# Weighted sum of an attention stage: which operand TensorE loads and which one moves

## The chip, the cores and the metric

The kernel runs on the 8 cores of one Trainium2 chip. Each core computes 256 of the 2048 rows, with no exchange between cores. The metric is the device time of one execution in microseconds, that of the slowest core.

## The reference

A row block `x` (2048 x 256, f32) passes four stages: a depooling block, a quantized feed-forward, an attention over 1601 keys, and a quantized feed-forward with a depthwise convolution. The change lies in the third:

```python
Q = _split_heads(query, H) * depth ** (-0.5)
k_mem, v_mem = jnp.split(memory, 2, axis=2)
K = _split_heads(k_mem, H)
V = _split_heads(v_mem, H)
logits = jnp.einsum('bhqd,bhkd->bhqk', Q, K) + b[0]
logits = logits + -1e+30 * (1.0 - mask)
weights = jax.nn.softmax(logits, axis=-1)
out = jnp.einsum('bhqk,bhkd->bhqd', weights, V)
```

There are 8 heads of 32 channels. The mask drops a front part of the keys, so a core that sees this in a flag works on the last 512 keys alone; that branch is the one that runs here. The result is added to the rows, and the last feed-forward follows.

## The kernel before, in words

Each core holds two tiles of 128 tokens and a "halo" of 2 neighbouring rows. The program is written by hand for each engine, with semaphores between them; the order of an engine's work is the order of its code.

The attention runs over 17 units: the 8 heads of tile 0, five heads of tile 1, the halo with all heads at once, the other three heads of tile 1 (`units`). `attend` on TensorE is a software pipeline: pass `u` issues the scores of unit `u` (L1366 and L1368: queries loaded, 512 keys moving), the transposes of the softmax weights of unit `u-2` (L1384, four blocks of 128 keys, f32), and the weighted sum of unit `u-3` (`weigh`, L1403). Small pieces of other work are inserted at given passes by the lists `between` and `late`: the query transposes of tile 1 at pass 5 (L1290, L1294), the halo's down projection at pass 10 (L1283), and so on. ScalarE takes the exponential (L593) and copies the transposed weights from PSUM to the tile `ET` (L602). VectorE adds the mask and finds the row minimum of the negated scores (L1066).

In the weighted sum, `ET` holds for each block of 128 keys the weights with keys on partitions and 128 tokens along the row. `V` has keys on partitions and 256 channels, 32 per head. Before, the 32 columns of `V` are the loaded operand and the 128 columns of `ET` move; the sum comes out by channels, 32 partitions for each head. So it has to be turned once a tile: VectorE copies it to SBUF (`weighted`, L947, tile `attT`), TensorE turns it back by two transposes (`weighted_rows`, L1308), and VectorE scales it by the reciprocal sums (`third`, L938) and adds the rows (L942). For tile 0 this lies inside the pipeline at passes 11 to 13, for tile 1 behind its end. The halo's weighted sum (L1399) already has the turned weights loaded and 256 columns of values moving.

Every f32 matmul of the code appears in the trace as two loads and two matmuls, a transpose as one of each; a unit's four blocks are therefore eight pairs on L1403 and four on L1384.

Of the kernel before, what the change touches and what calls it, by code (L numbers as in the profile page):

```python
# [7 lines left out]
P = 128  # L8
# [23 lines left out]
S, D, KEYS, DC, H = 2048, 256, 1601, 512, 1024  # L32
DH = D // HEADS
# [7 lines left out]
DK, HK = D // P, H // P  # L41
# [37 lines left out]
def build(nc, T, out_d):  # L79
    held = ExitStack()  # L80
    with held:
# [7 lines left out]
        def shared(*shape, dt=F32):  # L89

            size = int(np.prod(shape))
            words = (size * {F32: 4, BF16: 2}[dt] + 31) // 32 * 8
            a = arena[:, at[0]:at[0] + words]
            at[0] += words
            assert at[0] <= ARENA, at
            if dt is not F32:
                a = a.bitcast(dt)
            a = a[:, 0:size]
            names = "abc"[:len(shape)]
            sizes = {n: w for n, w in zip(names[:-1], shape[:-1])}  # L100
            return a.rearrange(f"p ({' '.join(names)}) -> p {' '.join(names)}", **sizes)
# [3 lines left out]
        def bank(i, n=1):  # L105
            return banks[:, i, :] if n == 1 else banks[:, i:i + n, :]
# [15 lines left out]
        ident = sb("ident", P)[:, :]  # L122
# [98 lines left out]
        Sc_tail, Ex_tail = shared(2, LIVE_TAIL * P), shared(2, LIVE_TAIL * P)  # L221
        ET = shared(2, LIVE_TAIL, P)
        zq = shared(NT, D)
        attT, att, atth = shared(DK, P), shared(D), shared(D)
        UNITS = TILES * HEADS + 1
        mn, mnc = sb("mn", UNITS), sb("mnc", UNITS, (KT + 3) // 4)
        esum, resum = sb("esum", UNITS), sb("resum", UNITS)
        X3 = X1


        bn4, mv4, r4 = sb("bn4", NT, 6), sb("mv4", NT, 2), sb("r4", NT)
# [4 lines left out]
        am4, rc4, sc4, dq4 = (sb(n, NT) for n in ("am4", "rc4", "sc4", "dq4"))  # L236
        wq4e = sb("wq4e", 1)
        q4, q4T = sb("q4", NT, D, dt=BF16), sb("q4T", DK, COLS, dt=BF16)
        undo = sb("undo", COLS)
# [13 lines left out]
        def semaphores(names):  # L253
# [6 lines left out]
        sem = semaphores("plug1 var rstd v_step a_step g_step set0 cum_ps onehots bm_ps bm cnt_ps E1 Dm_ps Dm ssq U z0 z0T_ps zT0 WinT "  # L260
                         "out_ps X1 XB X1b q1 q1T_ps q1T dq1 up_ps hp gl nmean gvar r2 w2h sc2 t2 q2 q2T_ps q2T "
                         "down_ps X2 wabs wsum_ps wrec wround wround_last w16 idx mcol mcol_ps flag maskneg Kh Km Kl K_ps Kab Kab_v zq Qm Ql Q_ps QA QB QT_ps QT halo_q QH "
                         "s_ps Sc Ex ET_ps ET pv_ps att attT attT_ps halo_ps X3 q4 q4T_ps q4T dq4 undo_ps undo h_ps hh cv0 cv1 tap cv2_even cv2_odd sl row_ps "
                         "sc5 t5 q5 q5T_ps q5T down5_ps Y att_v rest_mask")

        block = held.enter_context(nc.Block())
# [385 lines left out]
        def _(dve):  # L652
# [3 lines left out]
            def step(inst):  # L656

                inst.then_inc(sem["v_step"], 1)
                steps[0] += 1
# [261 lines left out]
            def inverted(t):  # L921

                for a, b in spans(t):
                    step(V_.reciprocal(resum[:, a:b], esum[:, a:b]))
# [6 lines left out]
            def third(t):  # L931

                h = 0
                dve.wait_ge(sem["attT_ps"], t + 1)
                settled()
                for a, b in spans(t):
                    mine = slice(h * DH, (h + b - a) * DH)
                    step(V_.tensor_tensor(att[:, mine].rearrange("p (h d) -> p h d", d=DH), bank(PV_BANK[t])[:, D:2 * D][:, mine].rearrange("p (h d) -> p h d", d=DH),  # L938
                                          resum[:, a:b].unsqueeze(2).broadcast_to([P, b - a, DH]), ALU.mult))
                    h += b - a  # L940
                settled()
                V_.tensor_tensor(X3[:, t, :], att[:, :], X2[:, t, :], ALU.add).then_inc(sem["X3"], 1)  # L942

            def weighted(t):

                dve.wait_ge(sem["att"], (1, 3)[t])
                V_.tensor_copy(attT[:, :, :], bank(PV_BANK[t])[:, 0:D].rearrange("p (k n) -> p k n", k=DK)).then_inc(sem["attT"], 1)  # L947

            def spans(t):

# [70 lines left out]
            def last_tiles():  # L1021

                last_rows([0], 12)
                halo_weighted()
                halo_third()
                row_stats(HALO, 2)
                weighted(1)
                inverted(1)
                third(1)
                row_stats(1, 3)  # L1030
                step(V_.bn_aggr(mv4[0:2, HALO, :], bn4[0:2, HALO, :]))
                settled()
                step(V_.bn_aggr(mv4[:, 1, :], bn4[:, 1, :]))
                settled()
                V_.tensor_scalar(r4[:, 1:NT], mv4[:, 1:NT, 1], EPS, None, ALU.add).then_inc(sem["var"], 1)  # L1035
                last_rows([HALO, 1], 13)

            def scores(nkt, kt0):
                cs = chunks(nkt)
                Sc, mask = (Sc_tail, masktail) if nkt == LIVE_TAIL else (Sc_all, maskneg)  # L1040


                between = [(1, lambda: second(1)), (1, lambda: row_norm(1, X2, "X2", 2, bn3, mv3, r3)), (2, lambda: queries(1)), (3, lambda: query_parts(1)),
                           (4, lambda: quantized2(HALO)), (6, lambda: queries_turned(1)), (10, lambda: second(HALO)), (10, lambda: row_norm(HALO, X2, "X2", 3, bn3, mv3, r3)),
                           (8, lambda: weight_clip(2)), (14, lambda: weight_clip(3)), (11, lambda: queries(HALO)), (12, halo_queries)]

                late = [(11, lambda: weighted(0)), (12, lambda: inverted(0)), (13, lambda: third(0)), (13, lambda: row_norm(0, X3, "X3", 1, bn4, mv4, r4))]
                dve.wait_ge(sem["maskneg"], 1)
                if nkt == KT:
                    for _, piece in between:  # L1050
                        piece()
                    between = []
                    dve.wait_ge(sem["rest_mask"], 2)
                made = [0]
                for u, (h, t) in enumerate(us):
                    n = 2 * HEADS if h is None else P
                    for at_u, piece in between + late:
                        if at_u == u:
                            piece()
                    if u >= 2:  # L1060
                        dve.wait_ge(sem["Ex"], u - 1)
                    for c, (a, b) in enumerate(cs):
                        i = u * len(cs) + c
                        dve.wait_ge(sem["s_ps"], i + 1)
                        low = mn[0:n, u:u + 1] if len(cs) == 1 else mnc[0:n, u, c:c + 1]
                        V_.tensor_tensor_reduce(Sc[0:n, u % 2, a * P:b * P], bank(i % 2)[0:n, 0:(b - a) * P], mask[0:n, a * P:b * P],  # L1066
                                                1.0, 3.0e38, ALU.add, ALU.min, low).then_inc(sem["Sc" if len(cs) == 1 else "att_v"], 1)
                    if len(cs) > 1:
                        made[0] += len(cs)
                        dve.wait_ge(sem["att_v"], made[0])  # L1070
                        V_.tensor_reduce(mn[0:n, u:u + 1], mnc[0:n, u, :], AX.X, ALU.min).then_inc(sem["Sc"], 1)
                last_tiles()
# [61 lines left out]
        def _(pe):  # L1134
# [166 lines left out]
                    last = TR(bank(3)[:, 2 * k:2 * k + 2], zq[0:2, HALO, k * P:(k + 1) * P], ident[0:2, 0:2])  # L1301
                last.then_inc(sem["halo_q"], 1)

            def weighted_rows(t):

                pe.wait_ge(sem["attT"], t + 1)
                for k in range(DK):
                    last = TR(bank(PV_BANK[t])[:, D + k * P:D + (k + 1) * P], attT[:, k, :], ident)  # L1308
                last.then_inc(sem["attT_ps"], 1)

            def halo_rows():

                pe.wait_ge(sem["halo_ps"], 1)
# [15 lines left out]
            def attend(nkt, kt0):  # L1329
# [2 lines left out]

                between = [(2, lambda: pe.wait_ge(sem["wrec"], 4)),
                           (5, lambda: query_parts(1)), (7, lambda: turned2(HALO)), (10, lambda: down(HALO)), (12, halo_queries)]
                late = [(12, lambda: weighted_rows(0)), (19, halo_rows)]
                if nkt == KT:
                    for _, piece in between:
                        piece()
# [50 lines left out]
                def weigh(u, c):  # L1389
                    h, t = us[u]  # L1390
                    n = 2 * HEADS if h is None else P
                    a, b = cs[c]
                    i = u * ng + c
                    pe.wait_ge(sem["ET"], i + 1)
                    for j in range(a, b):
                        v = Vrest[:, kt0 + j, :] if kt0 + j < TAIL else V[:, kt0 + j - TAIL, :]
                        first, final = j == 0, j == nkt - 1
                        if h is None:
                            last = M(bank(3)[0:n, 0:D], ET[:, i % 2, j - a, 0:n], v, start=first, stop=final)  # L1399
                        else:  # L1400

                            o = bank(PV_BANK[t])[h % 4 * DH:(h % 4 + 1) * DH, h // 4 * P:(h // 4 + 1) * P]
                            last = M(o, v[:, h * DH:(h + 1) * DH], ET[:, i % 2, j - a, :], start=first, stop=final)  # L1403
                    last.then_inc(sem["pv_ps"], 1)
                for u in range(len(us) + 3):
                    for at_u, piece in between + late:
# [13 lines left out]
            def to_the_end(nkt, kt0):  # L1420
                attend(nkt, kt0)

                def last_turned(i, t):
# [7 lines left out]
                    for k in range(DK):  # L1431
                        last = TR(bank16(Q4_BANK[t])[:, k * n:(k + 1) * n], q4[0:n, t, k * P:(k + 1) * P], ident16[0:n, 0:n])
                    last.then_inc(sem["q4T_ps"], 1)
                weighted_rows(1)
                for i, t in enumerate((0, HALO, 1)):
                    last_turned(i, t)
                pe.wait_ge(sem["q4T"], NT)
# [72 lines left out]
```

## Time and profile before

| | |
|---|---|
| median of 3 runs | 152.45 us (152.39 to 152.89) |
| the profiled execution's own time | 152.07 us |
| its span, core 0, the slowest | 150.3 us (cores 149.2 to 150.3) |
| TensorE matmul busy | 94.9 us, 63% |
| VectorE busy | 98.7 us, 66% |
| ScalarE busy | 77.7 us, 52% |
| mean granted TensorE clock, core 0 | 0.773 of full speed |

The page gives for each engine its busy time and the idle time before each group of instructions, with what ended it; the chain of waits tells which work ended last at each moment. The granted clock has two levels, 1.0 (2.4 GHz) and 0.5 (1.2 GHz). The profiled execution took 0.38 us less than the median.

### The profile page before, as it was taken

How to read it: one execution, taken by the hardware profiler on the slowest of the kernel's cores; microseconds unless marked ns; L12 is line 12 of the kernel's file. 1: busy time of each engine (PE TensorE's matmuls, PEld its weight loads, DVE VectorE, ACT ScalarE, POOL GpSimd, SP SyncE). 2: the span in 40 equal slices, each digit the busy share in tenths (PEclk: the TensorE clock that was granted, in tenths of full speed). 3: DMA queues.
4: the chain of work that ended last, by engine and by line, in shares of the span. 5: the costliest groups of instructions: out<-in, count | busy, mean ns of one | idle time of the engine just before them, and what ended most of it. 6: DMA issues, size and time to landing. Idle time of an engine off the chain costs nothing.

```text
span 150.3 us, 1869 instructions; the slowest of 8 cores (149.2 to 150.3 us)
## 1 busy us (share of the span) xinstructions
PE 94.9 (63%) x580; PEld 59.0 (39%) x586; DVE 98.7 (66%) x269; ACT 77.7 (52%) x140; POOL 42.8 (28%) x64
## 2 busy tenths in 40 slices
PE   0138579934494102565799999899999338635291
PEld 0125155433322102244156667574647135213270
DVE  0766525399789898558797464768471783989911
ACT  0006256269933997985257756455546104573640
POOL 6005913001198525965360000101000011651000
PEclk9999999965559955555559999999999955555558
DMA  3889436998996100000000000000000000000002
GB/s 86 164 153 186 104 136 153 245 209 246 386 278 236 37 0 0 0 0 7 0 0 0 0 7 0 0 0 0 4 0 0 0 0 0 0 2 0 0 11 79
DMA packets 7711, 10.25 MB, mean 68 GB/s; under 512 B 1408, under 2 KB 6272, under 8 KB 7696
## 3 DMA queue, kind: packets, MB, share of 16 engines
q1 hardware_dynamic: 5792, 8.54, 21.0%
q10 hardware_dynamic: 1712, 0.94, 3.2%
q0 software_dynamic: 192, 0.59, 1.0%
q8 instruction: 7, 0.11, 0.3%
q14 instruction: 8, 0.07, 0.2%
HBM read 9.81 MB, written 0.26 MB: 67 GB/s over the span
## 4 chain that ended last, share of the span: by engine, by line
PE 37%; DVE 29%; DMA 12%; POOL 8%; issue 8%; ACT 4%; DVEq 0%; PEldq 0%; POOLq 0%; ACTq 0%
PE banks L1403 11%; PE banks L1384 7%; DMA arena<-in_ctx,idx 5%; DMA Krow<-in_k 5%; PE banks L1368 4%; DVE arena L825 3%; PE banks L1366 3%; POOL rc L366 2%; PE banks L1464 2%; DVE arena L1091 2%; POOL arena L412 2%; DMA lens_i<-in_lens 2%; DVE W L754 2%; DVE arena L1083 2%; ACT arena L638 2%
## 5 line engine op out<-in xcount | busy, mean ns | idle before, releaser
L1066 DVE CUSTOM_DVE_ANT_0 arena<-banks,masktail 128x512 f32<-128x512 f32 (+1 forms) x17 | 11.7, 687 | 10.5 <-PE banks L1368 10.0
L1403 PE MATMUL banks<-arena,V 128*32 128x128 f32 x128 | 17.6, 283 | 0.0
L602 ACT ACTIVATE arena<-banks 128x512 f32<-128x512 f32 (+1 forms) x17 | 9.7, 572 | 14.1 <-PE banks L1384 14.1
L366 POOL TENSOR_TENSOR rc<-r,halfpow 128x1 f32<-128x1 f32 (+3 forms) x6 | 5.3, 880 | 38.5 <-DVE r L1035 16.6
L593 ACT ACTIVATE arena<-arena,mn 128x512 f32<-128x512 f32 (+1 forms) x17 | 12.2, 718 | 7.1 <-DVE mn L1066 7.1
L1403 PEld LDWEIGHTS banks<-arena,V 128*32 128x32 f32 x128 | 13.1, 113 | 3.2 <-issue 3.0
L1384 PE MATMUL banks<-ident,arena 128*128 128x128 f32 (+1 forms) x68 | 11.8, 299 | 0.3 <-PE banks L1399 0.3
L1384 PEld LDWEIGHTS banks<-ident,arena 128*128 128x128 f32 (+1 forms) x68 | 7.6, 149 | 5.4 <-ACT arena L593 3.9
L1368 PE MATMUL banks<-KB,QB 64*128 64x512 bf16 x16 | 7.1, 441 | 2.5 <-ACT QA L559 1.2
L384 POOL TENSOR_SCALAR staged<-staged,wrec 128x2048 f32<-128x2048 f32 x3 | 5.9, 1970 | 9.1 <-DVE wrec L745 9.1
L1273 PE MATMUL banks<-ident,q 128*128 128x128 bf16 (+1 forms) x24 | 2.4, 260 | 8.5 <-DVE q L864 8.5
L471 ACT ACTIVATE W<-staged 128x2048 bf16<-128x2048 f32 x4 | 7.6, 1894 | 0.0
L366 POOL TENSOR_TENSOR rp<-r,halfpow 128x1 f32<-128x1 f32 (+1 forms) x3 | 1.6, 541 | 20.0 <-DVE r L880 20.0
L482 ACT ACT_TABLE_LOAD x1 | 1.3, 1283 | 11.6 <-issue 11.6
L1444 PE MATMUL banks<-ident,arena 128*128 128x128 f32 x16 | 4.5, 434 | 4.1 <-ACT arena L635 4.1
L638 ACT ACTIVATE arena<-arena,convb,convw 128x256 f32<-128x256 f32 x8 | 4.7, 598 | 4.3 <-DVE arena L1083 4.1
L1283 PE MATMUL banks<-W,q2T 128*128 128x256 bf16 (+1 forms) x24 | 4.8, 365 | 2.4 <-ACT q2T L555 2.4
L538 ACT ACTIVATE arena<-arena 128x512 f32<-128x512 f32 (+1 forms) x6 | 3.7, 624 | 4.7 <-DVE arena L825 4.7
L369 POOL DMA_INDIRECT arena<-in_ctx,idx x3 | 3.1, 1038 | 9.9 <-DVE idx L716 9.3
L1273 PEld LDWEIGHTS banks<-ident,q 128*128 128x128 bf16 (+1 forms) x24 | 1.8, 124 | 9.3 <-DVE q L864 9.1
L1366 PE MATMUL banks<-KA,QA 128*128 128x512 bf16 x11 | 4.9, 448 | 0.8 <-issue 0.8
L1263 PE MATMUL banks<-W,q1T 128*128 128x512 bf16 (+1 forms) x11 | 4.6, 589 | 1.1 <-DVE wrec L745 1.1
(231 smaller groups left out, 252.7 us busy)
## 6 DMA issues: line engine op xcount, KB each, us to landing
staged<-in_w SPq DMA_DIRECT2D x4, 1024.0 KB, 16.5
Krow<-in_k SPq DMA_DIRECT2D x1, 512.0 KB, 7.5
row_h<-in_b SPq DMA_DIRECT2D x1, 512.0 KB, 12.6
row_h<-in_ln_g SPq DMA_DIRECT2D x1, 512.0 KB, 13.0
row_h<-in_ln_b SPq DMA_DIRECT2D x1, 512.0 KB, 16.2
V<-in_v SPq DMA_DIRECT2D x1, 512.0 KB, 17.1
KTtail<-in_kT SPq DMA_DIRECT2D x1, 512.0 KB, 17.0
X<-in_x SPq DMA_DIRECT2D x1, 384.0 KB, 5.6
```

The lines of the kernel that those rows point to most:

```text
L366: g.tensor_tensor(out, var, halfpow[0:out.shape[0], 0:out.shape[1]], ALU.pow).then_inc(sem["rstd"], 1)
L384: g.tensor_scalar(Wst[i], Wst[i], wrec[:, i:i + 1], ROUND, ALU.mult, ALU.add).then_inc(sem["wround_last"], 1)
L471: A.activation(W16[i][:, :], Wst[i][:, :], ACT.Abs, accum_out=asum[:, i:i + 1]).then_inc(sem["wabs"], 1)
L593: A.activation(Ex[0:n, u % 2, :], Sc[0:n, u % 2, :], ACT.Exp, bias=mn[0:n, u:u + 1], scale=-1.0, accum_out=esum[0:n, u:u + 1]).then_inc(se ...
L602: A.activation(ET[:, i % 2, 0:b - a, 0:n], bank(4 + i % 2)[:, 0:(b - a) * P].rearrange("p (a n) -> p a n", n=P)[:, :, 0:n], ACT.Copy).then ...
L638: A.activation(cv0[:, c, :], hh[:, c, 1:1 + ROWS], ACT.Identity, bias=convb[:, c:c + 1], scale=convw[:, c, 1:2]).then_inc(sem["cv0"], 1)
L1066: V_.tensor_tensor_reduce(Sc[0:n, u % 2, a * P:b * P], bank(i % 2)[0:n, 0:(b - a) * P], mask[0:n, a * P:b * P], 1.0, 3.0e38, ALU.add, ALU. ...
L1283: last = M(psD[t][0:n, :], q2T[:, t, k, 0:n], w0bT[:, k, :], start=k == 0, stop=k == HK - 1)
L1366: M(o, QA[:, t, h, :], KA[:, h, :], start=True, stop=False)
L1368: last = M(o, QB[r, t, h // 2, :], KB[r, h // 2, :], start=False, stop=True)
L1384: last = TR(bank(4 + i % 2)[:, (j - a) * P:(j - a) * P + n], Ex[0:n, u % 2, j * P:(j + 1) * P], ident[0:n, 0:n])
L1403: last = M(o, v[:, h * DH:(h + 1) * DH], ET[:, i % 2, j - a, :], start=first, stop=final)
```

## The change

The operands of the weighted sum change places: the 128 x 128 block of `ET` is loaded and the 32 columns of values move. The sum comes out with tokens on partitions, each head in its own 32 columns of the same PSUM bank. With that the turning falls away: `weighted` (a VectorE copy) and `weighted_rows` (two transposes) are removed for both tiles, with the tile `attT` and the semaphores `attT` and `attT_ps`; `third` now waits on `att` and reads the first 256 columns of the bank.

```diff
             def third(t):
 
                 h = 0
-                dve.wait_ge(sem["attT_ps"], t + 1)
+                dve.wait_ge(sem["att"], (1, 3)[t])
                 settled()
...
-            def weighted(t):
-
-                dve.wait_ge(sem["att"], (1, 3)[t])
-                V_.tensor_copy(attT[:, :, :], bank(PV_BANK[t])[:, 0:D].rearrange("p (k n) -> p k n", k=DK)).then_inc(sem["attT"], 1)
...
                 halo_third()
                 row_stats(HALO, 2)
-                weighted(1)
                 inverted(1)
                 third(1)
...
-                late = [(11, lambda: weighted(0)), (12, lambda: inverted(0)), (13, lambda: third(0)), (13, lambda: row_norm(0, X3, "X3", 1, bn4, mv4, r4))]
+                late = [(12, lambda: inverted(0)), (13, lambda: third(0)), (13, lambda: row_norm(0, X3, "X3", 1, bn4, mv4, r4))]
...
-            def weighted_rows(t):
-
-                pe.wait_ge(sem["attT"], t + 1)
-                for k in range(DK):
-                    last = TR(bank(PV_BANK[t])[:, D + k * P:D + (k + 1) * P], attT[:, k, :], ident)
-                last.then_inc(sem["attT_ps"], 1)
...
-                late = [(12, lambda: weighted_rows(0)), (19, halo_rows)]
+                late = [(19, halo_rows)]
...
-                            o = bank(PV_BANK[t])[h % 4 * DH:(h % 4 + 1) * DH, h // 4 * P:(h // 4 + 1) * P]
-                            last = M(o, v[:, h * DH:(h + 1) * DH], ET[:, i % 2, j - a, :], start=first, stop=final)
+                            o = bank(PV_BANK[t])[:, h * DH:(h + 1) * DH]
+                            last = M(o, ET[:, i % 2, j - a, :], v[:, h * DH:(h + 1) * DH], start=first, stop=final)
...
-                weighted_rows(1)
```

TensorE's order at passes 11 to 13 of the pipeline, before (the sizes are columns loaded x columns moving; `arena` is the shared scratch in which `ET` and the softmax weights lie):

```order
L1403 MATMUL banks<-arena,V 32x128 x4
L1301 MATMUL banks<-ident,arena 128x2 x2
L1308 MATMUL banks<-ident,arena 128x128 x2
L1366 MATMUL banks<-KA,QA 128x512
L1368 MATMUL banks<-KB,QB 128x512
L1384 MATMUL banks<-ident,arena 128x128 x4
L1403 MATMUL banks<-arena,V 32x128 x4
L1362 MATMUL banks<-KTtail,QH 16x512 x2
```

and with the change (the line numbers of the changed file are lower by 13 here):

```order
L1390 MATMUL banks<-V,arena 128x32 x4
L1295 MATMUL banks<-ident,arena 128x2 x2
L1353 MATMUL banks<-KA,QA 128x512
L1355 MATMUL banks<-KB,QB 128x512
L1371 MATMUL banks<-ident,arena 128x128 x4
L1390 MATMUL banks<-V,arena 128x32 x4
L1349 MATMUL banks<-KTtail,QH 16x512 x2
```

The number of weighted-sum matmuls is the same, their shape goes from 32x128 to 128x32, and the two transposes of tile 0 are gone; nothing else has moved.

VectorE's order behind the last unit, before:

```order
L966 TENSOR_TENSOR X<-banks,XB 2x256
L929 BN_STATS bn<-X 2x6
L947 COPY arena<-banks 128x256
L924 RECIPROCAL resum<-esum 128x5
L924 RECIPROCAL resum<-esum 128x3
L938 TENSOR_TENSOR arena<-banks,resum 128x160
```

and with the change:

```order
L961 TENSOR_TENSOR X<-banks,XB 2x256
L929 BN_STATS bn<-X 2x6
L924 RECIPROCAL resum<-esum 128x5
L924 RECIPROCAL resum<-esum 128x3
L938 TENSOR_TENSOR arena<-banks,resum 128x160
```

The copy is gone, and the reciprocals now stand ahead of the wait for the last weighted sum.

## Rows read from the trace of the kernel before

**Rows 1.** The page, parts 1 and 2: engines, and the granted clock in 40 slices

```profile
PE 94.9 (63%) x580; PEld 59.0 (39%) x586; DVE 98.7 (66%) x269; ACT 77.7 (52%) x140; POOL 42.8 (28%) x64
...
PEclk9999999965559955555559999999999955555558
```

**Rows 2.** The page, part 4: the chain of waits by engine

```profile
PE 37%; DVE 29%; DMA 12%; POOL 8%; issue 8%; ACT 4%; DVEq 0%; PEldq 0%; POOLq 0%; ACTq 0%
```

**Rows 3.** Busy time in five stretches, core 0; the clock follows POOL

```profile
core 0: us, PE busy (x) PEld busy (x) DVE busy (x) ACT busy (x) POOL busy (x), PEclk, DMA share, GB/s
71.30:75.75 4.45, 3.63 (x9) 1.31 (x10) 3.33 (x13) 0.97 (x3) 1.94 (x4) 0.50 0.00 0
75.75:79.24 3.49, 3.49 (x14) 1.94 (x13) 3.38 (x7) 2.06 (x6) 1.80 (x1) 0.50 0.00 0
84.60:86.85 2.25, 2.25 (x15) 1.40 (x14) 0.70 (x2) 2.22 (x5) 0.00 (x0) 1.00 0.01 4
117.00:120.20 3.20, 0.77 (x6) 0.59 (x6) 2.33 (x10) 0.56 (x2) 0.22 (x1) 1.00 0.00 0
125.30:136.90 11.60, 7.20 (x28) 4.04 (x28) 9.61 (x21) 6.26 (x12) 6.04 (x8) 0.50 0.00 1
```

**Rows 4.** The chain in order of time, core 0: start us, us, what

```profile
72.97 0.82 issue
...
74.38 0.54 PE banks L1368
74.91 1.04 PE banks L1384 x4
...
77.96 1.63 PE banks L1403 x8
79.60 0.32 PE banks L1366
79.92 0.32 PE banks L1368
80.24 0.59 PE banks L1384 x4
80.83 0.99 PE banks L1403 x8
81.82 0.55 PE banks L1290 x8
...
99.30 0.37 PE banks L1308 x2
...
101.78 1.30 PE banks L1362 x3
...
117.05 0.44 DVE arena L947
...
118.00 0.50 DVE arena L938 x2
```

**Rows 5.** What VectorE waited for in a pass (timeline around 85 us)

```profile
85.86 0.69 DVE L1066 CUSTOM_DVE_ANT_0 arena<-banks,masktail 128x512 f32<-128x512 f32 x1 [1.55 <-PE banks L1368]
```

**Rows 6.** Groups by shape on TensorE: busy us, mean ns of one

```profile
L1403 PE MATMUL banks<-arena,V 128*32 128x128 f32 x128 | 17.6, 283 | 0.0
...
L1283 PE MATMUL banks<-W,q2T 128*2 128x256 bf16 x8 | 1.0, 272 | 0.0
```

**Rows 7.** Timeline: f32 loads of 128 columns, core 1 at 2.4 GHz

```profile
27.55 0.30 PEld L1167 LDWEIGHTS banks<-asum,ones 128*128 128x128 f32 x2 [0.22 <-DVE flag L769]
27.77 0.52 PEld L1207 LDWEIGHTS banks<-arena 128*128 128x128 f32 x3
```

**Rows 8.** Timeline: f32 loads of 128 columns, core 0 at 1.2 GHz

```profile
122.76 0.92 PEld L1428 LDWEIGHTS banks<-ident,dq 2*128 2x128 f32 x4 [4.63 <-DVE dq L673]
```

**Rows 9.** Timeline: f32 transposes with 2 and with 16 columns moving, core 0

```profile
99.02 0.28 PE L1301 MATMUL banks<-ident,arena 2*128 2x2 f32 x2
...
107.45 0.42 PE L1384 MATMUL banks<-ident,arena 16*128 16x16 f32 x4
```

More of the change, by code:

```diff
@@ L223, in build @@
         zq = shared(NT, D)
-        attT, att, atth = shared(DK, P), shared(D), shared(D)
+        att, atth = shared(D), shared(D)
         UNITS = TILES * HEADS + 1
@@ L262, in build @@
                          "down_ps X2 wabs wsum_ps wrec wround wround_last w16 idx mcol mcol_ps flag maskneg Kh Km Kl K_ps Kab Kab_v zq Qm Ql Q_ps QA QB QT_ps QT halo_q QH "
-                         "s_ps Sc Ex ET_ps ET pv_ps att attT attT_ps halo_ps X3 q4 q4T_ps q4T dq4 undo_ps undo h_ps hh cv0 cv1 tap cv2_even cv2_odd sl row_ps "
+                         "s_ps Sc Ex ET_ps ET pv_ps att halo_ps X3 q4 q4T_ps q4T dq4 undo_ps undo h_ps hh cv0 cv1 tap cv2_even cv2_odd sl row_ps "
                          "sc5 t5 q5 q5T_ps q5T down5_ps Y att_v rest_mask")
@@ L937, in third @@
                     mine = slice(h * DH, (h + b - a) * DH)
-                    step(V_.tensor_tensor(att[:, mine].rearrange("p (h d) -> p h d", d=DH), bank(PV_BANK[t])[:, D:2 * D][:, mine].rearrange("p (h d) -> p h d", d=DH),
+                    step(V_.tensor_tensor(att[:, mine].rearrange("p (h d) -> p h d", d=DH), bank(PV_BANK[t])[:, mine].rearrange("p (h d) -> p h d", d=DH),
                                           resum[:, a:b].unsqueeze(2).broadcast_to([P, b - a, DH]), ALU.mult))
```

## Prediction

> **What bounds the kernel now.** I read the page first. No engine is full: TensorE's matmuls take 63% of the span, VectorE 66% [rows 1], so shares decide nothing, and the chain of waits comes next. TensorE holds the largest share of it, 37% [rows 2]. In order of time the chain then shows where: from the first weighted sum at 77.96 us on, it runs through TensorE, group after group, to the last weighted sum at 117 us [rows 4]. A settled pass is scores 0.32 + 0.32, transposes 0.59, weighted sum 0.99, in all 2.22 us, and in it TensorE never stops: 2.25 busy of 2.25 us [rows 3]. VectorE waits 1.55 us of a pass for the scores [rows 5], and its work in that stretch is 0.70 us [rows 3]. So here a microsecond of TensorE is a microsecond of the kernel, and nobody else has a claim.
>
> Then the clock, which the slices show [rows 1] and the table of stretches dates [rows 3]. The attention begins at 1.2 GHz. From 71.30 to 75.75 TensorE works with pauses, among them 0.82 us with no releaser [rows 4], and stays at 1.2. From 75.75 to 79.24 the first weighted sum joins the scores and transposes, matmul follows matmul without a pause, and behind that stretch stands 2.4 GHz. It holds until TensorE has had 0.77 us of work in 3.20 us (117.00 to 120.20), then falls to 1.2. In the last feed-forward TensorE is busy 7.20 of 11.60 us and gets 1.2 GHz. The reader should see that the fast clock of the attention was brought on with the weighted sum's moving columns in the stretch, and that is what this change takes away.
>
> **The change, part by part.** *The pairs.* There are 128 pairs on the line of the weighted sum [rows 6], 8 in each of 16 units. At present 128 columns move in each. Eight pairs last 0.99 us at 2.4 GHz, of which I put 0.12 down to the first load and the change-over, so a pair takes 0.109 us; this is the moving side. With 32 columns it becomes a quarter, 0.027 us, or 0.055 us at 1.2 GHz. The load grows from 32 to 128 columns of f32. At 2.4 GHz two take 27.77 - 27.55 = 0.22 us until the third starts, so 0.11 us each [rows 7]; at 1.2 GHz four take 0.92 us [rows 8], 0.23 each or a little less, as the last is counted to its end. I take 0.22, twice the fast one. The pair is now bound by its load, and there is hardly anything left to win: 0.11 where 0.109 stood.
>
> The Trainium skill, TensorE: Matmul & The Clock Gate, section LDWEIGHTS (loading the stationary operand), speaks against the change in the same way: the load's time follows its columns, not its rows, at 1.2 columns a nanosecond, so 27 ns become 107 ns. By it the sum at 2.4 GHz would be as above, but the passes at 1.2 GHz would cost no more in loads than at 2.4; rows 8 show twice as much, and the measurement decides.
>
> Does a load lie behind the preceding matmul? The trace has no f32 pair of this shape. Bounds: hidden, 0.11; in series, 0.11 + 0.027 = 0.137. Two transposes with 2 moving columns take 0.28 us, four with 16 take 0.42 [rows 9]; per further pair 0.07, with eight times the columns. I take hidden, and keep the other end.
>
> *At 2.4 GHz* the weighted sum then costs 8 x 0.11 + 0.03 + 0.09 = 1.00 us against 0.99: +0.2 us in 16 units, +3.4 at the other end (8 x 0.027 = 0.21 a unit).
>
> *The turning.* Tile 0's two transposes stand on the chain with 0.37 us [rows 4] and go. Its copy on VectorE is covered by that engine's wait of 1.55 us and costs nothing either way; were VectorE the bound, it would be worth the 0.44 us of its twin. Behind the last unit the chain goes from the copy's start at 117.05 to the scaling's start at 118.00 [rows 4]: 0.95 us, which goes whole, since the scaling may start on the semaphore that the copy waited for, and the reciprocals now stand ahead of it. Together -1.3 us. No DMA, no queue and no work of ScalarE or POOL moves; ScalarE's copies of the turned weights stay, as does the halo's sum.
>
> *The clock.* Here I choose. A pass at 1.2 GHz has scores 0.54 + 0.54 and transposes 1.04 [rows 4], then eight loads of 0.22, 0.05 for the last stream and 0.1 for the change-over, 1.9: in all 4.02 us. In nearly half of it the array is being loaded with little moving. No stretch of the trace consists of bare loads, so it does not tell whether they bring the fast clock as moving columns do. Between the stretch that brought it (75.75) and those that didn't (71.30, 125.30), a pass whose moving operands pause for almost half its time is nearer to the latter. I take it that the clock stays at 1.2 until something dense comes along. That is the halo's score unit at pass 13: three of its four matmuls take 1.30 us at 2.4 GHz [rows 4], so four run some 3.4 us at 1.2, back to back, with transposes behind them.
>
> The Trainium skill, same page, Part 1: The HAM clock gate, says that the slow clock is the default and that sustained activity of the array lifts it. By it the time hangs on whether loading counts as activity; the trace agrees with the rise after 75.75 to 79.24.
>
> The sum, against the profiled execution's 152.07 us:
> - Pass 3's weighted sum, which before ran partly at 2.4 GHz: 1.9 - 1.63 = +0.3.
> - Passes 4 to 12, nine at 1.2 instead of 2.4 GHz: 9 x (4.02 - 2.22) = +16.2.
> - Pieces that double in them: query transposes, 8 in 0.55 [rows 4] and 4 more, +0.8; the halo's down projection, 1.0 [rows 6], +0.9; the halo's scores, 1.73, +1.7.
> - From pass 13 on, 2.4 GHz. At least once it should fall again, as moving columns are scarcer; I put one pass for that, +1.8.
> - The turning, -1.3.
>
> 152.07 + 0.3 + 16.2 + 3.4 + 1.8 - 1.3 = 172.5 us. The median of the runs lies 0.38 above the profiled one; against terms of this size I leave that aside and forecast **172.5 us**. Its own range is 165 to 180: down to the rise at pass 10, up to loads in series (9 passes x 8 x 0.05 = 3.6, and a rise or a fall that costs two more passes).
>
> **The rivals.**
> *Faster: the loads keep the clock up.* If the array's loading counts like moving columns, passes without a pause bring 2.4 GHz at pass 4 as now; the place is the first weighted sum, and the point that decides is the granted clock around 80 us. Then 152.07 - 1.3 + 0.2 = 151.0, with the median's 0.38 **151.3 us**. For it: TensorE is never without an instruction in a pass. Against it: rows 8 lie in a stretch at 1.2, though a short one, and loads never were all there was. 0.20.
>
> *The clock stays, but load and stream run in series.* 152.07 - 1.3 + 3.4 = **154.2 us**. Against it rows 9. 0.08.
>
> *The clock comes early.* The query transposes at pass 5 or the down projection at pass 10 are dense pieces as well. Rising behind pass 5: 0.3 + 2 x 1.8 + 0.8 - 1.3, **155.5 us**. Behind pass 10: 0.3 + 7 x 1.8 + 0.8 + 0.9 - 1.3, **165.4 us**. The time is that of the slowest core, so all eight would have to be early. 0.12.
>
> That the change does not do what it says I exclude: the order shows 32x128 become 128x32 and the turning gone.
>
> **How the numbers follow.** Forecast 0.60, early clock 0.12, series at full clock 0.08, faster 0.20. The range reaches from the series case, 154, to the upper end of the forecast, 180, and leaves out the faster rival, which is the 0.20. It is wide because one unknown, the clock, is worth 20 us. About 0.3% can be told from no change, here 0.5 us. Faster by more: the rival at 151.3, 0.19, since its lower part could end within the bound; within it: 0.03, from there and from the low end of the series case; slower: 0.78.
>
> **What would show it.** Right: the weighted sum's loads at about 0.11 us at 2.4 GHz and 0.22 at 1.2, its matmuls one load apart; the granted clock at 0.5 through passes 4 to 12 and up behind the halo's scores; passes of about 4 us; neither copy nor transposes behind the last unit, and about 1 us less there. Wrong: 2.4 GHz from 80 us on (the faster rival, or 154 if pairs are 0.137 apart); a fast clock from pass 6 on; or passes in which VectorE or ScalarE, not TensorE, ends the waits.

## The result and the profile after

The changed kernel takes **165.19 us** (median of 4 runs, 164.32 to 165.91) against 152.42 us beside it: ratio 1.082, 95% interval 1.077 to 1.088. The profiled execution took 164.32 us, its span is 162.5 us on core 4. Ratios here and below compare fast runs alone; where a form has none (bursts ahead of pass 4, 64 columns), most of its runs count as slow, because in them some cores get the fast clock late, and the median is that of all its runs.

The page of the changed kernel, parts 1, 2 and 4, answering [rows 1] and [rows 2]:

```profile
PE 108.5 (67%) x582; PEld 71.6 (44%) x582; DVE 98.1 (60%) x267; ACT 77.6 (48%) x140; POOL 43.6 (27%) x64
...
PEclk9999999985895555555555555555599955675558
...
PE 51%; DVE 26%; POOL 9%; issue 6%; ACT 3%; DMA 2%; DVEq 0%; PEldq 0%; POOLq 0%; ACTq 0%
```

TensorE's share of the chain went from 37% to 51%, VectorE and ScalarE are busy as before. In the clock's slices the row of nines over the attention is now a row of fives. The stretches of core 4 date it (columns as in [rows 3]):

```profile
74.40:78.16 3.76, 3.76 (x16) 2.65 (x14) 3.65 (x8) 2.31 (x6) 1.81 (x1) 0.50 0.00 0
78.16:81.72 3.56, 3.56 (x17) 2.77 (x16) 2.40 (x8) 2.24 (x6) 0.00 (x0) 0.50 0.00 0
82.99:101.10 18.11, 18.11 (x79) 13.60 (x77) 5.67 (x13) 7.48 (x17) 0.00 (x0) 0.50 0.01 1
...
114.62:117.70 3.08, 3.08 (x6) 0.44 (x6) 0.00 (x0) 0.00 (x0) 0.55 (x1) 0.60 0.00 0
119.10:121.03 1.93, 1.93 (x16) 1.47 (x14) 1.87 (x4) 1.11 (x3) 0.00 (x0) 1.00 0.04 8
```

The first line is the stretch with the first weighted sum: TensorE is busy 3.76 of 3.76 us, as it was in 3.49 of 3.49 us before [rows 3], but now 1.2 GHz goes on behind it. From there TensorE works with hardly a pause (0.29 us at 106.66), 18.11 of 18.11 us in one stretch, and is granted 1.2 GHz all the while. 2.4 GHz comes in the stretch of 3.08 us in which the halo's score matmuls run. The chain of core 4 in order of time gives the prices, to be set beside [rows 4]:

```profile
78.16 0.43 PE banks L1353
78.59 0.54 PE banks L1355
79.13 1.04 PE banks L1371 x4
80.17 1.55 PE banks L1390 x8
81.72 0.85 PE banks L1284 x8
82.57 0.43 PE banks L1288 x4
...
101.18 1.80 PE banks L1277 x8
...
114.62 3.08 PE banks L1349 x4
...
119.10 0.21 PE banks L1353
119.32 0.32 PE banks L1355
119.64 0.58 PE banks L1371 x4
120.22 0.81 PE banks L1390 x8
...
129.42 1.02 PE banks L1390 x8
...
130.56 0.50 DVE arena L938 x2
```

A pass at 1.2 GHz takes 0.43 + 0.54 + 1.04 + 1.55 = 3.56 us, one at 2.4 GHz 1.92; before it was 2.22 at 2.4 GHz. Behind the last weighted sum the scaling (L938) starts after 0.12 us; the copy and the transposes are gone.

The eight cores do not get the fast clock at the same place. In this execution only cores 0 and 4, the slowest two, stay at 1.2 GHz until the halo's scores. On cores 1, 2, 5, 6 and 7 the clock rises behind the halo's down projection at pass 10: the weighted sum that starts there at about 105.3 to 105.6 us takes 0.82 to 0.83 us instead of 1.56. Cores 1 and 2 fall to 1.2 GHz again two passes later. Core 3 rises behind the query transposes of pass 5, the rival "the clock comes early":

```profile
core 3: 150.0 us, clock 0.772
core 4: 162.5 us, clock 0.692
```

The chain of core 3:

```profile
82.21 0.85 PE banks L1284 x8
83.06 0.43 PE banks L1288 x4
...
84.45 0.88 PE banks L1371 x4
85.33 0.81 PE banks L1390 x8
```

The transposes at 84.45 end faster than they began, the next weighted sum takes 0.81 instead of 1.55 us. The same program is 12.5 us shorter on a core whose clock is up at pass 5 and not at pass 13. The metric is the slowest core, so this core's luck is worth nothing. In the four executions 2 of 32 core spans are as short as that (150.0 and 151.2 us); the others lie between 157.1 and 164.1.

### The profile page after: what moved, and what is told of

Read it like the earlier page. It is cut to its first block, busy times and chain, and to the rows that moved or that the text cites. A ratio compares the mean times of both kernels' runs of the same rounds, so it can differ in the third digit from the quotient of the medians.

```text
span 162.5 us, 1865 instructions; the slowest of 8 cores (150.0 to 162.5 us)
## 1 busy us (share of the span) xinstructions
PE 108.5 (67%) x582; PEld 71.6 (44%) x582; DVE 98.1 (60%) x267; ACT 77.6 (48%) x140; POOL 43.6 (27%) x64
## 4 chain that ended last, share of the span: by engine, by line
PE 51%; DVE 26%; POOL 9%; issue 6%; ACT 3%; DMA 2%; DVEq 0%; PEldq 0%; POOLq 0%; ACTq 0%
PE banks L1390 13%; PE banks L1371 9%; PE banks L1355 5%; PE banks L1353 4%; PE banks L1186 3%; DVE arena L825 3%; PE banks L1201 2%; POOL rc L366 2%; DVE arena L1085 2%; DMA lens_i<-in_lens 2%; PE banks L1349 2%; POOL arena L369 2%; PE banks L1450 2%; POOL arena L412 2%; DVE W L754 2%
## 5 line engine op out<-in xcount | busy, mean ns | idle before, releaser
L1390 PEld LDWEIGHTS banks<-V,arena 128*128 128x128 f32 x128 | 24.1, 280 | 0.5 <-issue 0.4
L1390 PE MATMUL banks<-V,arena 128*128 128x32 f32 x128 | 23.6, 341 | 0.0
L1371 PE MATMUL banks<-ident,arena 128*128 128x128 f32 (+1 forms) x68 | 15.9, 375 | 0.3 <-PE banks L1386 0.3
L1371 PEld LDWEIGHTS banks<-ident,arena 128*128 128x128 f32 (+1 forms) x68 | 10.3, 190 | 7.5 <-issue 5.2
L1353 PE MATMUL banks<-KA,QA 128*128 128x512 bf16 x16 | 9.1, 567 | 1.8 <-issue 0.8
L1355 PE MATMUL banks<-KB,QB 64*128 64x512 bf16 x16 | 9.0, 563 | 0.0
L1430 PE MATMUL banks<-ident,arena 128*128 128x128 f32 x16 | 4.0, 398 | 4.8 <-ACT arena L635 4.8
L1277 PE MATMUL banks<-W,q2T 128*128 128x256 bf16 (+1 forms) x24 | 5.6, 414 | 2.4 <-ACT q2T L555 2.4
L1430 PEld LDWEIGHTS banks<-ident,arena 128*128 128x128 f32 x16 | 2.6, 198 | 6.1 <-ACT arena L635 6.1
## 6 DMA issues: line engine op xcount, KB each, us to landing
staged<-in_w SPq DMA_DIRECT2D x4, 1024.0 KB, 16.2
row_h<-in_ln_b SPq DMA_DIRECT2D x1, 512.0 KB, 12.1
```

The source lines that it names most:

```text
L1353: M(o, QA[:, t, h, :], KA[:, h, :], start=True, stop=False)
L1355: last = M(o, QB[r, t, h // 2, :], KB[r, h // 2, :], start=False, stop=True)
L1371: last = TR(bank(4 + i % 2)[:, (j - a) * P:(j - a) * P + n], Ex[0:n, u % 2, j * P:(j + 1) * P], ident[0:n, 0:n])
L1390: last = M(o, ET[:, i % 2, j - a, :], v[:, h * DH:(h + 1) * DH], start=first, stop=final)
L1430: last = TR(o, sl[:, c, i * P:(i + 1) * P], ident)
```

## The experiments

The theory: the loads hide behind one another and cost little; the time is lost because a pass whose weighted sum moves 32 columns doesn't bring 2.4 GHz. The rivals: the loads keep the clock down or cost the time themselves; and in the other direction, loads count for the clock as moving columns do.

**One tile at a time.** Tile 0 keeps the old weighted sum with its turning and tile 1 gets the new one (`hyb_new1`, of which the cut below shows a part), or the reverse (`hyb_new0`):

```diff
+                        elif t == 1:
+                            o = bank(PV_BANK[t])[:, h * DH:(h + 1) * DH]
+                            last = M(o, ET[:, i % 2, j - a, :], v[:, h * DH:(h + 1) * DH], start=first, stop=final)
                         else:
...
-                weighted(1)
...
-                weighted_rows(1)
```

> Tile 0's weighted sums as before (128 columns moving, turned afterwards), tile 1's as in the change. Clock theory (the change loses because its passes do not bring 2.4 GHz): the clock rises near 79 us as before, tile 1's eight passes run in about 1.93 us where 2.22 stood (8 x -0.28 = -2.2), and the turning behind the last unit goes (-0.95): about 149.3 us, 148.5 to 150.5; if the clock falls again within tile 1, up to 153. Rival (a load of 128 columns simply costs more, whatever the clock): half of the change's loss of 12.8 us, about 158.

> Tile 0's weighted sums as in the change, tile 1's as before. Clock theory: passes 4 to 10 stay at 1.2 GHz, 7 x (3.55 - 2.22) = +9.3, the pieces in them +2.5, -0.4 for tile 0's turning; the clock rises at pass 10 or 11, when 128 columns move again: about 163, 160 to 166, nearly all of the change's loss with half of its edit. Rival (loads cost more at any clock): half of the loss, about 158.

Measured: 150.18 us for the new form in tile 1, ratio 0.988 (0.983 to 0.993), and 166.01 us for the new form in tile 0, ratio 1.092 (1.086 to 1.098). Both have the same eight units of the new form. In the first the clock stands at 1.00 on every core by 83 us. In the second one core of eight (150.4 us) rises at pass 5; of the others (158.8 to 164.0 us) four rise behind the down projection of pass 10, two in pass 11, the first with 128 moving columns again, and one in the halo's scores. The loads as such cannot be the price: where the clock is up already, the new form gains, some 0.9 of the 2.0 us by the turning behind the last unit. What counts is which form the first passes have.

**A burst ahead of pass 4**, with many moving columns and few loads, or the reverse. Six bf16 matmuls of 128 loaded and 512 moving columns, or six f32 matmuls of 128 loaded and one moving column, into a bank that holds nothing at that point:

```diff
+                def filler():
+                    for _ in range(6):
+                        M(bank(6), KA[:, 0, 0:P], KA[:, 0, :], start=True, stop=True)
...
+                        M(bank(6)[:, 0:1], KTtail[:, 0, 0:P], KTtail[:, 1, 0:1], start=True, stop=True)
```

> The change, with six additional matmuls ahead of pass 4 that move 512 bf16 columns each and whose result nobody reads. Clock theory: they cost 6 x 0.43 = 2.6 us at 1.2 GHz, the clock stands at 2.4 behind them, and the passes run in 1.93 us: about 152.4 - 1.3 - 14 x 0.28 + 2.6 + 1.3 (pass 3 at 1.2) = 151, 148 to 155 (the upper part if some cores fall back to 1.2 once). Rival (loads cost more at any clock): 165.2 + 2.6 = about 168.

> The change, with six additional f32 matmuls ahead of pass 4 that load 128 columns twice each and move one column; nobody reads the result. They fill the same time as the six of the other filler, 12 x 0.21 = 2.6 us at 1.2 GHz. If only moving columns bring the fast clock: it stays at 0.5 until the halo's scores, 165.2 + 2.6 = 167.8, 166 to 169. Rival (the loading of the array counts as well): the clock rises behind them and the time is near that of the moving filler, about 151.

Measured: 164.48 us with moving columns (6 runs, 163.19 to 165.34) and 166.8 us with loads (166.42 to 174.22). My 151 for the first was a miss: I had left out that all eight cores must rise. In the profiled execution six cores did, behind the burst, and took 148.1 to 150.8 us; core 4 (162.7) and core 7 (160.9) did not. With loads no core rose behind the burst; five rose between 87 and 91 us, behind the query transposes, where in the change one had. That is no accident of one execution: over all six, 27 of 48 core spans are below 155 us with the burst of loads (34 with the burst of moving columns), against 2 of 32 in the change. What in the burst helped these cores is not shown: it loads, and it also moves all that follows by 2.5 us.

**The same loads, more columns.** The cleanest separation leaves the loaded side and the number of pairs alone and moves the 32 columns of values two or four times; the copies land in columns that later heads overwrite, or that nobody reads:

```diff
-                            o = bank(PV_BANK[t])[:, h * DH:(h + 1) * DH]
-                            last = M(o, ET[:, i % 2, j - a, :], v[:, h * DH:(h + 1) * DH], start=first, stop=final)
+                            w = 4
+                            o = bank(PV_BANK[t])[:, h * DH:(h + w) * DH].rearrange("p (w d) -> p w d", d=DH)
+                            last = M(o, ET[:, i % 2, j - a, :], v[:, h * DH:(h + 1) * DH].unsqueeze(1).broadcast_to([P, w, DH]), start=first, stop=final)
```

> The change with four copies of the 32 value columns moving (128 columns, three quarters of them junk that later heads overwrite); the loaded side and the number of pairs stay as in the change. Theory (the clock follows the moving columns): 2.4 GHz from about 80 us on every core, as before the change, and 151.0 us (150 to 152.5): 152.2 without the turning's 1.3, pairs 0.11 apart. Rival (it is the loaded 128 columns of f32 that keep the clock down, whatever moves): clock at 0.5 until the halo's scores, 163 to 167.

> The change with two copies of the value columns moving (64). At 1.2 GHz the pair is still bound by its load, so a pass lasts as long as in the change (3.56 us), with twice the moving columns of the sum in it. Theory (moving columns decide): between the change and the 128-column form: more cores rise behind pass 3 to 5 than the one of eight in the change, slowest core 152 to 166, 160 taken. Rival (loads decide): as the change, 165.

Measured with 128 columns: **149.74 us**, ratio 0.9825 (0.9788 to 0.9862), a little below the range expected; a second time, on another chip, 149.80 us, ratio 0.982 (0.977 to 0.986). With 64 columns: 159.14 us, from 151.53 to 159.95, the cores of one execution between 145.3 and 157.5 us; two of them stayed at 1.2 GHz until about 104 and 105 us, five rose between 82 and 88 us and one at 77.

The chain of core 5 in the 64-column form, a pass at 1.2 GHz:

```profile
78.50 0.43 PE banks L1353
78.92 0.54 PE banks L1355
79.46 1.04 PE banks L1371 x4
80.50 1.60 PE banks L1391 x8
```

The reader should see 1.60 us where 32 columns took 1.55: the pass is nearly as long, the loads are the same, only the moving columns are doubled, and six cores of eight now rise early instead of one. Over all executions 26 of 32 core spans are below 151 us (five to eight in each, all eight in the execution of 151.53 us), against 2 of 32 below 155 us in the change. With four copies every core rises by 80 us. So with loads and pairs unchanged the moving columns decide where the clock rises, and the loads as the cause of the loss are out: the 128-column form has the change's loads, does four times the streaming and is 15 us faster.

**How much of the fast form is needed.** Four copies for the first four or two heads alone, one copy after that (`w = 4 if t == 0 and h < 4 else 1`, and `h < 2`):

> 128 columns moving for heads 0 to 3 of tile 0 only, 32 for the other 12 units. Theory: the first wide passes bring 2.4 GHz by about 80 us, and narrow passes of 1.93 us without a pause hold it: 152.2 - 1.3 (turning) - 12 x 0.28 = 147.5 us (146.5 to 149.5). Rival (narrow passes can't hold the clock that long either): it falls in the narrow passes and the time is 153 to 160.

> 128 columns moving for heads 0 and 1 of tile 0 only. Theory: on core 0 of before 2.4 GHz stood behind the first weighted sum, so two wide passes should do on every core: 152.2 - 1.3 - 14 x 0.28 = 147.0 us (146 to 149). Rival (two passes are too few on some core, and the slowest core keeps the time): a core at 0.5 until the halo's scores, 160 to 165.

Measured: 150.08 us, ratio 0.983 (0.980 to 0.987), and 150.42 us, ratio 0.984 (0.980 to 0.988). All cores rise by 80 us in both, two wide units are enough. But the time is above the 147.5 and 147.0 expected, for two reasons. One is a term of mine: I had counted 0.28 us per narrow pass as gain over the wide one, and most of that gain the wide form has too (0.89 against 0.81 us for the weighted sum, 2.01 against 1.93 for a pass). The other is the rival: core 0 of the first form falls to 1.2 GHz for 3.4 us next to the halo's weighted sum, and core 4 of the second at the same place:

```profile
106.42 0.32 PE banks L1355
106.73 1.04 PE banks L1371 x4
107.77 3.02 PE banks L1386 x8
```

The halo's sum (L1386) takes 1.84 us at 2.4 GHz; core 0 has a span of 147.9 us, the seven others 145.0 to 146.7. So wide units went back in beside the halo, with seven narrow ones between:

```diff
+                            w = 1 if (h >= 4 if t == 0 else h < 3) else 4
```

> 128 columns moving for heads 0 to 3 of tile 0 (as in the last look) and again for heads 3 to 7 of tile 1, next to the halo's unit; 32 for the seven units between. Theory (in the two forms with narrow units to the end, one core of eight fell to 1.2 GHz at 106.7 us because the narrow sums stood beside the halo's 16 moving columns): no core falls before 112 us, and 149.2 us (148.5 to 149.9): 149.74 of the form with 128 columns everywhere, less 7 x 0.08 (0.81 against 0.89 us a weighted sum). Rival (the narrow units in the middle already cost the clock): a core falls near 107 us again, 150.1 to 150.4 as the forms with two or four wide units.

> 128 columns moving in all units, once more, on the same chip: 149.7 us (149.2 to 150.2), ratio to before 0.982; with the run beside it this says whether the seven narrow units between are worth anything. Rival (the first look at it was lucky in where the clock rose): above 150.5.

Measured: 149.49 us, ratio 0.978 (0.974 to 0.983), beside the 149.80 of the form with 128 columns throughout. In the profiled execution no core falls before 115 us any more, as expected. The difference of 0.3 us between the two is within their intervals: that the narrow units are worth anything is not shown.

**Bare loads for longer**: 24 f32 matmuls with one moving column, in the change ahead of pass 4 and in the 128-column form ahead of pass 7 (there into another column of the bank).

```diff
+                    for _ in range(24):
+                        M(bank(6)[:, 0:1], KTtail[:, 0, 0:P], KTtail[:, 1, 0:1], start=True, stop=True)
```

> The change with 24 f32 matmuls of 128 loaded and 1 moving column ahead of pass 4: some 10 us of bare loads (12 loads took 2.51 us). What they compute is not used. Theory (loads alone don't bring 2.4 GHz): the granted clock is 0.5 on all cores through the whole stretch and the weighted sum behind it; time 165.2 + 10 = 175, and 165 to 177 where cores rise behind the query transposes. Rival (loads count as activity): 2.4 GHz on every core within the stretch, which then takes 6 to 8 us, and passes of 1.93 us from there: 152 + 3 to 5, 155 to 158.

> 128 columns moving in all units, and the same 24 matmuls of bare loads ahead of pass 7, where that form has 2.4 GHz on every core. Theory (loads alone don't hold 2.4 GHz either): the clock falls to 0.5 during or right behind the 5 us of loads and comes back with the wide passes; 149.7 + 5.2 for the loads + 2 to 4 for a pass or two at 1.2 GHz, 157 to 160. Rival (loads hold it): the clock stays at 1.0 from 80 us on, 149.7 + 5.2 = 155.

Measured: 175.92 us (175.12 to 176.06) and 159.34 us, ratio 1.046 (1.036 to 1.056). The first, core 2, as stretch and as chain:

```profile
79.00:88.00 9.00, 8.86 (x42) 8.80 (x43) 0.45 (x1) 0.70 (x2) 0.00 (x0) 0.50 0.00 0
```

```profile
77.67 10.19 PE banks L1325 x48
```

48 loads in 10.19 us, 0.21 each, and 0.50 throughout, on this core and on the other seven. In the second form 2.4 GHz stood before the loads; the stretches of its core 2 with the loads (84.90 to 93.04 us), and after them:

```profile
83.00:88.00 5.00, 5.00 (x47) 4.79 (x46) 0.70 (x2) 2.20 (x6) 0.00 (x0) 0.93 0.02 5
88.00:96.00 8.00, 7.62 (x35) 7.13 (x37) 1.83 (x3) 0.90 (x2) 0.00 (x0) 0.50 0.00 0
100.00:108.00 8.00, 7.44 (x54) 5.53 (x54) 4.43 (x17) 4.01 (x9) 0.54 (x1) 1.00 0.01 2
```

The clock falls in the midst of the loads, on all eight cores (between 87.3 and 90.3 us), though TensorE is busy 5.00 of 5.00 us, and is back once the wide passes run. In these two runs loads alone neither brought 2.4 GHz nor held it. They do not settle what the short burst of loads did.

## Why the prediction was right, and where its terms were off

Sign and cause were as forecast: pairs spaced by hidden loads, a clock that stays at 1.2 GHz, nothing left behind the last unit. The place, 1.2 GHz from pass 4 to pass 12 and the rise in the halo's scores, is that of the two slowest cores alone, and it is the slowest that makes the time; five cores rose at pass 10 and one at pass 5. The forecast of 172.5 us is 7.3 above the median, and that lies in two terms of the sum. On core 4 against core 0 of before:

| term | forecast | measured |
|---|---|---|
| pass 3's weighted sum | +0.3 | 1.54 - 1.63 = -0.1 |
| passes 4 to 12 | 9 x (4.02 - 2.22) = +16.2 | 9 x (3.56 - 2.22) = +12.1 |
| query transposes, halo's down projection, halo's scores | +3.4 | 0.51 + 1.36 + 1.67 = +3.5 |
| from the halo's transposes (pass 13) to the last weighted sum | +1.8 | 12.74 - 13.86 = -1.1 |
| turning | -1.3 | -0.37 - 0.94 = -1.3 |
| small pauses and scores behind inserted pieces | 0 | +0.8 |
| sum | +20.4 | +13.9 |

The executions differ by 164.32 - 152.07 = 12.3 us; the other 1.6 lie outside the attention. Most of it is the start: core 4 began its first weighted sum at 76.62 us, core 0 of before at 77.96 [rows 4], and the change touches nothing ahead of that.

- **The weighted sum at 1.2 GHz was mis-sized**, 1.9 for 1.55, and with it the pass, 4.02 for 3.56. The price of a load, 0.22, was near: the eight loads of a weighted sum start 0.21 us apart (79.75 to 81.25 us). But the first starts 0.42 us ahead of the weighted sum's place on the chain (80.17), behind the transposes, so seven stand on the chain and not eight, and the 0.1 for the change-over is not there. The scores that follow cost 0.43 instead of 0.54.
- **The weighted sum at 2.4 GHz was mis-sized** for the same reason, 1.00 for 0.81, and with it the later passes: I expected +0.01 a pass and measured 1.92 against 2.22. The later fall of the clock that I had put at +1.8 did not come on core 4 before its last weighted sum (on core 3 it did, at 108.96 us). The faster rival's 151.3 was too high for the same reason, as the forms with the clock up show.
- **The inserted pieces** came out by luck. The query transposes cost 0.51 for the 0.8 forecast, the down projection 1.36 for 0.9: I had taken the 1.0 us of [rows 6] for its cost, but on the chain of before it stood with 0.44.
- **Hidden or in series**: hidden. At 2.4 GHz the loads start 0.11 us apart (119.95 to 120.73 for eight), which is the bound for hidden loads and not the 0.137 in series. [rows 9] had said less than I took from them: their pairs stand 0.07 apart, less than one such load.
- **The load's price**: the Trainium skill, TensorE: Matmul & The Clock Gate, section LDWEIGHTS (loading the stationary operand), puts a load at its columns over 1.2 in ns, by which 128 columns are an estimated 107 ns. The trace agrees at 2.4 GHz (0.11 us from load to load), and at 1.2 GHz shows twice as much (0.21, in the passes and in the bare loads), which is why the sum went by the rows.
- **The clock** was the step on which all hung. It was a choice, at 0.60, that no row of before could decide. The changed kernel bore it out, and the long burst of bare loads bears out the reason given: TensorE was busy with them 8.86 of 9.00 us and the clock did not rise. By the Trainium skill, TensorE: Matmul & The Clock Gate, Part 1: The HAM clock gate, sustained activity of the array lifts the clock. The trace agrees where columns move (all eight cores up by 83 us in `hyb_new1` and with 128 columns).
- **The early rise** had 0.12 as a case of all cores. At pass 5 one core in eight showed it in the profile, at pass 10 five more, and the slowest core decided.

## What to carry to other kernels

Before a matmul's operands are exchanged to save moving columns, look at which work brought the fast clock in that stage: the saving can take away the very work that did. The price of a load and the price of a stream are not the whole price of a pair, so read the granted clock by stretch and by core, since the time is that of the core that rose last. Where a form with few moving columns is wanted for its layout, moving copies of the same columns in pairs that wait for their loads anyway is nearly free (0.89 against 0.81 us a weighted sum) and here makes 149.7 us out of 165.2.

## What was not expected of the hardware

**Loads start later where the number of loaded columns changes.** In the 128-column form as many columns move as before the change, and yet the weighted sum takes 0.89 us instead of 0.99 and the next scores 0.21 instead of 0.32. The timeline of weight loads of before around 86 us, where the weighted sum runs from 85.93 to 86.92:

```profile
85.28 0.42 PEld L1384 LDWEIGHTS banks<-ident,arena 128*128 128x128 f32 x4 [0.23 <-issue]
85.86 0.79 PEld L1403 LDWEIGHTS banks<-arena,V 128*32 128x32 f32 x8 [0.17 <-issue]
86.85 0.26 PEld L1273 LDWEIGHTS banks<-ident,q 2*128 2x128 bf16 x8 [0.20 <-issue]
```

and of the 128-column form around 89 us, where it runs from 88.83 to 89.73:

```profile
88.18 0.42 PEld L1371 LDWEIGHTS banks<-ident,arena 128*128 128x128 f32 x4 [0.23 <-ACT arena L593]
88.56 0.97 PEld L1391 LDWEIGHTS banks<-V,arena 128*128 128x128 f32 x8
89.45 0.10 PEld L1353 LDWEIGHTS banks<-KA,QA 128*128 128x128 bf16 x1
```

Before, the first load starts 0.07 us ahead of its group and the next group's 0.07 us ahead of the end; now it is 0.27 and 0.28. That the change between operands of 32 and of 128 columns holds the load back is argued from these rows, not tried by itself.

**Two groups of narrow loaded operands ran side by side.** Before, the halo's down projection (2 columns loaded) went in between the weighted sum's matmuls (32 columns loaded) and cost 0.44 us of the chain behind them, though its eight matmuls take 1.0 us [rows 6]:

```profile
92.87 0.66 PE banks L1403 x5
93.53 0.00 PE banks L1283
...
93.86 0.44 PE banks L1283 x5
```

With 128 columns loaded in the weighted sum the same piece stands alone behind it, 0.96 us at 2.4 GHz and 1.80 at 1.2. Part of what the new form gains per pass is given back here.

**Cores of one execution differ** in whether and where their clock rises: by pass 7 it is up on one of eight with 32 moving columns, on six with 64 and on all with 128. Why core 3 and not another rose early in the change stays open, as does why five cores rose behind the query transposes after the short burst of loads and only one of eight after the long one.
